# Forgetting attention's reciprocal roots: by Newton steps on GpSimd for two units at a time, with the output product later in the slot

## The edit

The window is two units instead of four, and the roots of q and k are begun two slots earlier before their use. ScalarE copies the mean squares of q and k (adding eps) into `MS`, where VectorE did. SyncE then folds the rows of `MS` (4, 4 and 2 x 2 rows of 512) into `VAR`, three blocks of 32 partitions of 64 columns. VectorE makes the first guess from the bits, in the middle of its slot. GpSimd runs eleven small instructions on `[96, 64]` tiles: one step of second order and one of third. The roots are stored one slot later. ScalarE's Ln, Exp and table preload are gone, and the orders of its and VectorE's late work no longer differ in window slots. The output product is one slot closer to its unit (`OUT` 4 instead of 5) and stands on VectorE after the six convolution taps instead of first. Selection matrices follow the new row layout.

```diff
-WIN = 4
+WIN = 2
+ROOT_SCALE = 1.8348544414191587e-20
...
-    AHEAD = 2 * WIN
-    OUT = WIN + 1
+    AHEAD = 4 * WIN
+    OUT = WIN + 2
...
-        q, o = i // WIN + 1, i // WIN - 1
+        q, o = i // WIN + 3, i // WIN - 1
         return (q if 0 <= q < U // WIN else None), (o if 0 <= o < U // WIN else None)
+
+    def folded(j):
+
+        return 32 * (min(j, U // WIN) + max(j - 4, 0))
...
-                                row = 32 * j + 2 * (u % WIN) + h
-                                sp.dma_start(RB[head(h), j, :], rows_dram[u // WIN, row:row + 1, :].broadcast_to([64, T])).then_inc(s.rb, 16)
-                    if i % WIN == 1 and windows(i - 1) != (None, None):
-                        j, r = (i - 1) // WIN + 1, rows_of(*windows(i - 1))
+                                row = ROWS * j + 2 * (u % WIN) + h
+                                sp.dma_start(RB[head(h), j, :], roots_dram[u // WIN, row:row + 1, :].broadcast_to([64, T])).then_inc(s.rb, 16)
+                    if i % WIN == 0 and windows(i - 2) != (None, None):
+                        j, r = (i - 2) // WIN + 3, rows_of(*windows(i - 2))
                         sp.wait_ge(s.r, j + 1)
                         sp.wait_ge(s.put, 16 * j)
                         sp.dma_start(rows_dram[j, r, :], R[j % 2][r, :]).then_inc(s.put, 16)
+                    if i % WIN == 1 and windows(i - 1) != (None, None):
+                        j, r = (i - 1) // WIN + 3, rows_of(*windows(i - 1))
+                        sp.wait_ge(s.r, j)
+                        sp.wait_ge(s.msq, min(j + 1, U // WIN))
+                        sp.wait_ge(s.mso, max(j - 3, 0))
+                        for g in range(3):
+                            if g < 2 and r.start == 0:
+                                sp.dma_start(VAR[32 * g:32 * g + 32, :], MS[32 * g:32 * g + ROWS, :]).then_inc(s.fold, 16)
+                            elif g == 2 and r.stop == 96:
+                                for h in range(2):
+                                    sp.dma_start(VAR[64 + 16 * h:80 + 16 * h, :], MS[64 + ROWS * h:64 + ROWS * h + WIN, :]).then_inc(s.fold, 16)
                     u = i - OUT
                     if real(u):
-                        sp.wait_ge(s.put, 16 * (u // WIN + 3))
+                        sp.wait_ge(s.put, 16 * (u // WIN + 5))
                         sp.wait_ge(s.og, u)
                         for h in range(2):
-                            row = 64 + 16 * h + u % WIN
-                            sp.dma_start(RO[head(h), :], rows_dram[u // WIN + 2, row:row + 1, :].broadcast_to([64, T])).then_inc(s.ro, 16)
+                            row = 2 * ROWS + WIN * h + u % WIN
+                            sp.dma_start(RO[head(h), :], roots_dram[u // WIN + 4, row:row + 1, :].broadcast_to([64, T])).then_inc(s.ro, 16)
...
+                    if q is not None:
+                        act.wait_ge(s.sa, WIN * q + WIN)
+                        act.wait_ge(s.fold, folded(q))
+                        act.activation(MS[0:64, :], ssps[0:64, :], ACT.Identity, bias=w.eps_rms[0:64, 0:1]).then_inc(s.msq, 1)
                     if o is not None:
                         act.wait_ge(s.so, WIN * o + WIN)
+                        act.wait_ge(s.fold, folded(o + 4))
...
-                    if q is not None or o is not None:
-                        j, r = (i - 1) // WIN + 1, rows_of(q, o)
-                        act.preload_act_table_set("natural_log_exp_and_others")
-                        act.wait_ge(s.msq, min(j + 1, U // WIN))
-                        act.wait_ge(s.mso, max(j - 1, 0))
-                        act.activation(MS[r, :], MS[r, :], ACT.Ln).then_inc(s.ln, 1)
-                        act.wait_ge(s.ln, j + 1)
-                        act.wait_ge(s.put, 16 * max(j - 1, 0))
-                        act.activation(R[j % 2][r, :], MS[r, :], ACT.Exp, scale=-0.5).then_inc(s.r, 1)
...
                 for i in range(-AHEAD, U + OUT + 2):
                     a, m, c, o, u = i + AHEAD, i + 1, i - OUT, i - OUT - 1, i + 2
-                    if real(o):
-                        dve.wait_ge(s.gated, o + 1)
-                        dve.wait_ge(s.ro, 32 * (o + 1))
-                        dve.wait_ge(s.wo, o // 2)
-                        dve.scalar_tensor_tensor(OG[o % 2][:, :], NUM[o % NR][:, :], ow[:, o % GA:o % GA + 1], RO[:, :], ALU.mult, ALU.mult).then_inc(s.og, 1)
...
+                        dve.wait_ge(s.msq, min(v + 5, U // WIN))
                         dve.scalar_tensor_tensor(MS[64:96, :], ssps[64:96, :], 1e-30, MS[64:96, :], ALU.add, ALU.add).then_inc(s.mso, 1)
-                    if q is not None:
-                        dve.wait_ge(s.sa, WIN * q + WIN)
-                        dve.wait_ge(s.r, q)
-                        dve.tensor_scalar(MS[0:64, :], ssps[0:64, :], RMS_EPS, None, ALU.add).then_inc(s.msq, 1)
...
+                    if real(o):
+                        dve.wait_ge(s.gated, o + 1)
+                        dve.wait_ge(s.ro, 32 * (o + 1))
+                        dve.wait_ge(s.wo, o // 2)
+                        dve.scalar_tensor_tensor(OG[o % 2][:, :], NUM[o % NR][:, :], ow[:, o % GA:o % GA + 1], RO[:, :], ALU.mult, ALU.mult).then_inc(s.og, 1)
+                    if q is not None or v is not None:
+                        j, r = (i - 1) // WIN + 3, slice(0, rows_of(q, v).stop)
+                        dve.wait_ge(s.fold, folded(j + 1))
+                        dve.wait_ge(s.r, j)
+                        dve.tensor_scalar(ROOT[r, :].bitcast(I32), VAR[r, :].bitcast(I32), 1, 0x7fffffff, ALU.logical_shift_right, ALU.bitwise_xor).then_inc(s.bits, 1)
...
+                    q, o = windows(i - 1) if i % WIN == 1 else (None, None)
+                    if q is not None or o is not None:
+                        j, r = (i - 1) // WIN + 3, slice(0, rows_of(q, o).stop)
+                        x, y, e, f = VAR[r, :], ROOT[r, :], STEP1[r, :], STEP2[r, :]
+                        pool.wait_ge(s.bits, j + 1)
+                        pool.tensor_scalar(y, y, ROOT_SCALE, None, ALU.mult).then_inc(s.ya, 1)
+                        pool.wait_ge(s.ya, j + 1)
+                        pool.tensor_tensor(e, y, y, ALU.mult).then_inc(s.yb, 1)
+                        pool.wait_ge(s.yb, j + 1)
+                        pool.tensor_tensor(e, e, x, ALU.mult).then_inc(s.yc, 1)
+                        pool.wait_ge(s.yc, j + 1)
+                        pool.tensor_scalar(e, e, -0.5, 1.5, ALU.mult, ALU.add).then_inc(s.yd, 1)
+                        pool.wait_ge(s.yd, j + 1)
+                        pool.tensor_tensor(y, y, e, ALU.mult).then_inc(s.y1, 1)
+                        pool.wait_ge(s.y1, j + 1)
+                        pool.tensor_tensor(e, y, y, ALU.mult).then_inc(s.ye, 1)
+                        pool.wait_ge(s.ye, j + 1)
+                        pool.tensor_tensor(e, e, x, ALU.mult).then_inc(s.yf, 1)
+                        pool.wait_ge(s.yf, j + 1)
+                        pool.tensor_scalar(f, e, 0.375, -1.25, ALU.mult, ALU.add).then_inc(s.yg, 1)
+                        pool.wait_ge(s.yg, j + 1)
+                        pool.tensor_tensor(f, f, e, ALU.mult).then_inc(s.yh, 1)
+                        pool.wait_ge(s.yh, j + 1)
+                        pool.tensor_scalar(f, f, 1.875, None, ALU.add).then_inc(s.yi, 1)
+                        pool.wait_ge(s.yi, j + 1)
+                        pool.wait_ge(s.put, 16 * max(j - 1, 0))
+                        pool.tensor_tensor(R[j % 2][r, :], y, f, ALU.mult).then_inc(s.r, 1)
```

More of the change, by code:

```diff
@@ L1241, in forget_units @@
     U = B * GA
-    AHEAD = 2 * WIN
-    OUT = WIN + 1
+    AHEAD = 4 * WIN
+    OUT = WIN + 2
     KR, VR, NR = 7, 8, 6
     THIRDS = ((0, slice(0, 171)), (1, slice(171, 342)), (3, slice(342, T)))
-    rows_dram = nc.dram_tensor("rms_rows", (U // WIN + 2, 96, T), F32, kind="Internal").ap()
+    ROWS = 2 * WIN
+    FOLD = 32 // ROWS
+    CUT = T // FOLD
+    rows_dram = nc.dram_tensor("rms_rows", (U // WIN + 4, 96, CUT), F32, kind="Internal").ap()
+    roots_dram = rows_dram.rearrange("j (r s) c -> j r (s c)", s=FOLD)
     def real(u):
@@ L1288, in forget_units @@
         MS = st.sb("ms", [96, T])
-        R = [st.sb(f"r{k}", [96, T]) for k in range(2)]
+        VAR, ROOT, STEP1, STEP2 = (st.sb(n, [96, CUT]) for n in ("var", "root", "step1", "step2"))
+        R = [st.sb(f"r{k}", [96, CUT]) for k in range(2)]
         kvps, sps, mps = (st.ps(n, [P, 2, T]) for n in ("kv", "s", "m"))
         nps, ssps = st.ps("n", [P, T]), st.ps("ss", [P, T])
-        s = st.sems("set ones kvp tap t1 t2 cv th sk sv vt vc qp qc q2 k2 sa so dsq msq mso ln r rb ro put cr0 cr1 cr2 qn kn qm km "
+        s = st.sems("set ones kvp tap t1 t2 cv th sk sv vt vc qp qc q2 k2 sa so dsq msq mso fold bits ya yb yc yd y1 ye yf yg yh yi r rb ro put cr0 cr1 cr2 qn kn qm km "
                     "mx red hi ml rt rr sc ex pv d1 d2 ds n2 nc gp tg sg gated og wo x")
@@ L1534, in _ @@
                         act.wait_ge(s.dsq, 4 * o + 3)
```

(8 more changed lines are left out.)

## The computation

```python
def group_rmsnorm(x, weight, num_groups, eps=EPS):
    ...
    rms = jnp.sqrt(jnp.mean(jnp.square(xg.astype(jnp.float32)), axis=-1, keepdims=True) + eps)
    return (xg / rms).reshape(shp) * weight
...
k = short_conv(k, kconv_w)
v = short_conv(v, vconv_w)
q = group_rmsnorm(q, qnw, H)
k = group_rmsnorm(k, knw, H)
...
scores = jnp.einsum('bhtd,bhsd->bhts', qh, kh) * scale
decay = cum[:, :, :, None] - cum[:, :, None, :]
scores = scores + decay
...
attn = jax.nn.softmax(scores, axis=-1)
out = jnp.einsum('bhts,bhsd->bhtd', attn, vh)
...
rms = jnp.sqrt(jnp.mean(jnp.square(out.astype(jnp.float32)), axis=-1, keepdims=True) + EPS)
out = out / rms * onw * (g * jax.nn.sigmoid(g))
out = out.reshape(Bx, Tx, H * Dh) @ Wo
```

## Where the time went without the edit

| | before |
|---|---|
| median of three runs | 2411.89 us |
| profiled execution | 2409.0 us, span 2407.1 us |
| TensorE, matmul busy in the span | 1917.6 us (80%) |
| VectorE busy | 1613.6 us (67%) |
| ScalarE busy | 1396.5 us (58%) |
| GpSimd busy | 919.5 us (38%) |
| granted TensorE clock over the span | 0.914 |
| stretch 1200 to 1400 us (inside the unit loop) | TensorE 192.91, VectorE 164.80, ScalarE 142.03, GpSimd 102.13 us busy; clock 1.00 |
| broadcasts into `RB` | 256 issues, median 2.9 us to landing |
| broadcasts into `RO` | 128 issues, median 3.0 us to landing |

### Profiler output for the unedited kernel

One profiled execution on the slowest core, in us unless ns is written; L12 is line 12 of the kernel. 1 busy time (PEld: TensorE's weight loads), 2 busy tenths in 40 slices (PEclk: granted clock), 3 DMA queues, 4 the chain that ended last, 5 costly groups with the idle time before them and its releaser, 6 DMA issues. The chain is left out here.

```text
span 2407.1 us, 35881 instructions
## 1 busy us (share of the span) xinstructions
PE 1917.6 (80%) x11731; PEld 872.8 (36%) x11731; DVE 1613.6 (67%) x2361; ACT 1396.5 (58%) x2254; POOL 919.5 (38%) x746
## 2 busy tenths in 40 slices
PE   5448886377775755899999999999999957599997
PEld 2113331343453422344444444444444413222222
DVE  5979995686447856778888888888886436711112
ACT  2446662333333334577777777777775533389995
POOL 0156663244014511345545555555555422700001
PEclk8779998588896977899999999999999988799999
DMA  2000000000000010111111111112111100411120
GB/s 89 0 13 0 0 0 0 1 1 1 0 1 0 1 38 24 39 58 57 57 57 57 57 57 57 56 59 57 57 57 58 46 19 18 114 40 48 46 53 36
DMA packets 66143, 86.12 MB, mean 36 GB/s; under 512 B 13344, under 2 KB 37216, under 8 KB 65888
## 3 DMA queue, kind: packets, MB, share of 16 engines
q1 hardware_dynamic: 60944, 81.37, 11.4%
q10 hardware_dynamic: 5040, 2.72, 0.4%
HBM read 72.12 MB, written 11.93 MB: 35 GB/s over the span
## 5 line engine op out<-in xcount | busy, mean ns | idle before, releaser
L2001 ACT ACTIVATE rt_p<-rt_ps_s 128x1024 f32<-128x1024 f32 x256 | 240.3, 1040 | 32.8 <-PE rt_ps_o L1946 17.4
L1634 DVE SCALAR_TENSOR_TENSOR fu_kv<-fu_ps_kv,fa_vec,fu_kv 128x511 f32<-128x511 f32 x366 | 252.6, 738 | 6.4 <-ACT fu_kv L1542 5.5
L1706 POOL TENSOR_TENSOR fu_p<-fu_p 128x768 f32<-128x768 f32 x64 | 116.7, 1823 | 260.2 <-PE fu_ps_n L1392 255.8
L1362 PE MATMUL fu_ps_s<-fu_qn,fu_kn 64*128 64x512 f32 (+3 forms) x1024 | 190.8, 470 | 7.4 <-ACT fu_p L1529 5.6
L601 POOL TENSOR_TENSOR scan_hC<-scan_h,scan_c 128x1024 f32<-128x1024 f32 x64 | 150.7, 2355 | 84.4 <-DVE scan_h L581 84.4
L1392 PE MATMUL fu_ps_n<-fu_p,fu_vt 128*64 128x512 f32 (+3 forms) x1024 | 166.0, 445 | 0.0
L526 PE MATMUL scan_ps_y<-scan_hC,w_ident 128*128 128x512 f32 x256 | 132.1, 640 | 40.9 <-POOL scan_hC L601 24.3
L581 DVE TENSOR_TENSOR_SCAN scan_h<-scan_dA,scan_ps_b 128x1024 f32<-128x1024 f32 x64 | 146.4, 2287 | 2.2
L1717 POOL TENSOR_TENSOR fu_num<-fu_num,fu_sg 128x512 f32<-128x512 f32 x64 | 81.3, 1270 | 172.3 <-DVE fu_sg L1667 172.3
L1946 PE MATMUL rt_ps_o<-rt_p,rt_va 128*32 128x512 f32 x1024 | 138.1, 611 | 10.0 <-ACT rt_p L2001 8.1
L1420 PE MATMUL fu_ps_kv<-w_XN,fa_wp 128*128 128x512 f32 x244 | 126.6, 643 | 16.7 <-DVE fu_cr L1599 15.3
(11 more groups left out here) (349 smaller groups left out, 4942.4 us busy)
## 6 DMA issues: line engine op xcount, KB each, us to landing
fu_rb<-rms_rows SPq DMA_DIRECT2D x256, 128.0 KB, 2.9
fu_ro<-rms_rows SPq DMA_DIRECT2D x128, 128.0 KB, 3.0
ra_stackq<-rope_parts SPq DMA_DIRECT2D x168, 32.0 KB
ra_stackk<-rope_parts SPq DMA_DIRECT2D x168, 32.0 KB
rope_parts<-rp_q SPq DMA_DIRECT2D x24, 128.0 KB, 2.0
rope_parts<-rp_k SPq DMA_DIRECT2D x24, 128.0 KB, 2.0
rms_rows<-fu_r SPq DMA_DIRECT2D x14, 192.0 KB, 2.1
w_X<-in_xT SPq DMA_DIRECT2D x4, 512.0 KB
```

Of the source, the lines that this page charges most:

```text
L1362: pe.matmul(sps[:, h, at:at + T - t * P], k[head(h), t * P:(t + 1) * P], q[head(h), t * P:T], start=(at == 0), stop=False)
L1634: dve.scalar_tensor_tensor(acc, projected(a, k)[:, 0:T - j], vec[:, a % GA, at:at + 1], acc, ALU.mult, ALU.add).then_inc(done, 1)
L1706: pool.tensor_tensor(tail, tail, P13[:, :, 0:3 * P], ALU.add).then_inc(s.d1, 1)
L2001: act.activation(pr[k % 2][i][:, :, :], sps[(U * n + u) % RING][:, :, :], ACT.Exp, scale=DH_B ** -0.5).then_inc(s.exp, 1)
```

## Expected

It took a SyncE and VectorE loop to bound the unit loop, 15.5 us per slot against 14.75: +48 us over 64 slots, less 11 to 16 us recovered, about +35 us, giving 2446 us, range 2405 to 2480.

## On the chip

The kernel now needs 1.0% more time.

The changed kernel took 2435.25 us, the median of four runs (2426.66 to 2445.95), against 2411.85 us before: a ratio of 1.0101, 95% interval 1.0068 to 1.0134. It is slower, by 23.4 us, and its runs spread more (19.3 us) than those of before (4.4 us). The profiled execution is the slowest of the four, 2445.95 us.

The account below looks back on a forecast made before the run.

Parts of the forecast that it names:

- the move of the product: Unit loop: output product after the taps delays SyncE's RO refill and RB behind it; +48 us over 64 slots.
- a closed loop through SyncE and VectorE: Unit loop: RO issue, query product, taps, output product take about 15.2 us per slot, 15.5 on average against 14.75.
- GpSimd's eleven instructions are small and fit its idle time: GpSimd in the unit loop: the new root instructions fit its idle time; no cost was put on them.
- the 11 to 16 us recovered: Whole kernel: 11 to 16 us subtracted for gains; dropping table loads returns most of 11 us of TensorE's waits.
- the 5 us for start and end: Layer's ends: one slot less in the tail and earlier roots at the start give perhaps 5 us, an estimate.
- The forecast's rival, the scales landing sooner: Unit loop: RB lands sooner, loop drops below TensorE's 14.2 us per slot; about 2380 us; chance of faster 0.15.

## Review

### Why the time came out, and where the terms and the mechanism were wrong

**The outcome.** Slower was forecast, 2446 us in a range of 2405 to 2480; 2435.25 us was measured, +23.4 where +34 was forecast. In the profiled executions the change lies in the unit loop alone: from ScalarE's first large exp of the first unit to that of the last it took 964.4 us instead of 926.6, or 15.31 us per slot instead of 14.71. The forecast had 15.5 instead of 14.75.

**The main cause.** VectorE's query product and GpSimd's key product of the same unit now run at the same time in most slots and obstruct each other: the query product took 1482 ns on average instead of 996 (over 1.0 us in 39 of 58 cases instead of 14 of 60), and behind it in VectorE's order are the taps and the maxima that TensorE waits for (51.5 us of 900 instead of 22.1). Two parts of the change each suffice for it. The output product in mid-slot holds SyncE back, so that the scales for both products come late and release them together; and eleven Newton instructions occupy GpSimd for 4.2 us, up to the start of the next slot, so that the gate, the square of k and the key product run late. With a second tile for the output's scales, so that SyncE isn't held, the kernel still took 2425.7 us; with the Newton steps left out and SyncE still held, 2426.1 us; with both removed 2391.3 us, with the query product at 763 ns and TensorE's wait for the maxima at 19.5 us. Removing one brings back 9 to 10 us, removing both 44.

Not all of the 44 us is overlap. On the kernel with two tiles, leaving out the Newton steps shortened the slots behind a window (every second slot; the one in front of it does the roots' work of two units) from 16.55 to 15.75 us, and the stretch between the first and the last unit's exp by 21.3 us. Another 11 us came from the layer's two ends: 77.1 to 71.8 us from its first VectorE instruction to the first exp, 41.1 to 35.5 from the last exp to the next layer. No forecast had this term.

**Right: the move of the product is dear, by way of SyncE.** 48 us were forecast. Made alone on the kernel before, the move took it to 2472.4 us against 2410.7. Without Newton steps it cost 46 us (2426.1 against 2380.2 with the product first), and 35 of these went when SyncE was no longer held (2391.3). The other 11 us stay with the product in mid-slot: 15.75 instead of 15.33 us in each slot behind a window. That they belong to its place in VectorE's order is likely, but not shown, as the product was never put first with two tiles.

**Wrong: "a closed loop through SyncE and VectorE of about 15.2 us per slot results".** The loop isn't what sets the usual slot of the changed kernel. With it opened by a second tile the slots stayed at 14.52 and 16.55 us. What the hold did there beside the overlap was to make the scales up to 2 us late in some slots: five of the profiled execution's slots took 19.2 to 19.6 us, since TensorE stood for over 2 us and its clock fell afterwards. With two tiles there were none, and the time fell by 9.5 us. That the forecast average was nearly right is luck: another delay cost about what the loop would have.

**Wrong: "GpSimd's eleven instructions are small and fit its idle time".** The term was put at nothing. They are small (240 to 370 ns), but run one behind the other behind the slot's last sum, and its idle time lies elsewhere, in front of the sums of the next slot. With the product first in the slot they cost 87 us (2467.4 against 2380.2 without them), with it in mid-slot and SyncE not held 34. With the change as it is they cost 9 us, no more than they add at the layer's ends (78.7 instead of 72.5 us in front of the first exp, 42.5 instead of 36.8 behind the last), because in the slots SyncE's hold does the same harm already. That is also why the early place was no way out: putting the product back there alone made the kernel 32 us slower than the change.

**Mis-sized: "less the 11 to 16 us recovered".** With the Newton steps left out and the product first, the kernel took 2380.2 us, 31 less than before. That is what two-unit windows and roots without Ln, Exp and table loads give back when nothing new obstructs; some 13 us of it lie at the layer's ends. The sum also took TensorE's shorter waits off a slot that it said another loop sets, where they could not count. Of the 5 us for start and end, 0.6 came with the Newton steps in. So the terms, taken in this order, were 46 for the move, -31 given back and 9 for the Newton steps, where 48, -13 and 0 were forecast: two errors of opposite sign. They do not add up in another order, as the 87 us show.

**The other side.** The forecast's rival, the scales landing sooner, was tried with the second tile and gave 2425.7 us, not 2380. It needed GpSimd free as well: with both 2391.3 us were reached.

**ScalarE's small squares.** Dropping them from the changed kernel (2432.6 us, 2423.3 to 2433.6) changed nothing that can be told from the change's own 2426.7 to 2446.0.

### What to carry to other kernels

Before an instruction is moved later on an engine, follow who waits for it in other queues: here it was the DMA queue, whose one order put the loads of the next slot behind a buffer held by the moved product. Idle time of an engine is no room for a chain unless it lies between the chain's input and the next instruction that matters; and if VectorE and GpSimd then run two-input instructions from SBUF side by side, either can be the one that is held, and here it was the one on the path. When undoing either of two suspects gives little back, undo both together before both are acquitted. And when a forecast of the time comes true, look at its terms one by one all the same.

### What the runs showed of the hardware

**VectorE and GpSimd on SBUF.** The same query product (128x512, float32, inputs in SBUF) took 0.74 us alone, 1.86 us when GpSimd's key product started 0.04 us behind it, and 2.52 us when it started during GpSimd's square of k and the key product followed. The key product kept 1.26 to 1.27 us in all three. In the last of them the query product ended at 1291.23 us, behind the key product's end at 1290.69: it had not got its turn between two GpSimd instructions. By the Trainium skill, "SBUF — State Buffer", section "Who interferes with whom", a VectorE instruction with two SBUF inputs contends with a GpSimd instruction that reads SBUF; the trace agrees.

Which of the two gives way is not fixed. In the kernel before, the output product started 0.07 us behind the square of k and did get its turn, and it was the key product behind it that took 1.71 us:

```profile
1354.73 1.03 POOL L1696 TENSOR_TENSOR fu_sqk<-fu_ks 128x512 f32<-128x512 f32 x1
1354.80 1.51 DVE L1607 SCALAR_TENSOR_TENSOR fu_og<-fu_num,fu_ow,fu_ro 128x512 f32<-128x512 f32 x1 [1.38 <-POOL fu_num L1717]
...
1355.73 1.71 POOL L1701 TENSOR_TENSOR fu_kn<-fu_ks,fu_rb 128x512 f32<-128x512 f32 x1
```

In 39 of that kernel's 60 key products between 1000 and 1900 us it was so: they started during the output product and took over 1.4 us. What decides it, no run here shows.

**The clock of TensorE.** Inside the changed kernel's loop from 1000 to 1900 us it was at its upper level (2.4 GHz, granted 1.00) except in five places. Each was right behind a stand of 2.07 to 2.43 us: after that of 2.40 us the clock fell to the lower level (1.2 GHz, granted 0.50 from 1610 to 1612 us) and was back at 1.00 by 1614 us, so that a late transfer of 2 us made a slot 3 us longer. Stands of up to 1.80 us left it at 1.00. A long stand did not always bring it down, though: one of 2.38 us in the kernel before (at 1856.65 us) and one of 2.91 us in the kernel without Newton steps (at 1541.36 us) were followed by 1.00. The Trainium skill, "TensorE: Matmul & The Clock Gate", section "What's actually happening", says that the gate is set by how busy the array has been recently; the five falls agree with that, and the two exceptions show that the length of one stand alone does not tell.
